# Moving the last two adds of a routed layer across a block boundary

### What is the reference?

```python
def reference(x, ctx, mask, ...):
    x = x + L0_xattn(layernorm(x), ctx, mask)
    x = x + L0_ffn(layernorm(x))
    x = x + L1_xattn(layernorm(x), ctx)
    x = x + L1_ffn(layernorm(x))
    return x

def ffn(x):                               # per token
    topk_w, topk_idx = top_k(softmax(x @ gate_weight.T), 2)
    y = sum over the two experts e of topk_w * (silu(x @ g_e) * (x @ u_e)) @ d_e
    return y + (silu(x @ sg) * (x @ su)) @ sd
```

### Which lines change?

The first layer's `feed_forward` issues 37 of its 39 adds. The last two are issued by GpSimd as the first instructions of its block in the second layer's `prep`, with the same wait for the add before. So that they can be, the list of target rows `row_token` is allocated for the whole program, once for both layers, as `y` already was. The second layer's own adds stay where they are, and so does the wait in `early`.

```diff
@@ -113,7 +113,7 @@
 
 
 def prep(nc, tag, kv_heads, ctx_t, wk, wv, wq_t, wo, gq, gk, mask, a_d, v_d, early, gk_pair, first, s_group,
-         loaded, kept=None):
+         loaded, kept=None, carried=None):
 
 
     normed = mask is None
@@ -415,6 +415,9 @@
 
         @block.gpsimd
         def _(pool):
+            if carried is not None:
+                for k in range(MAX_BLOCKS - CARRIED, MAX_BLOCKS):
+                    carried(pool, k)
             if mask is not None:
 
                 for p in range(2):
@@ -1045,6 +1048,7 @@
 START_ORDER = (1, 2, 3, 0)
 STAGED = 3
 NOTES = 4
+CARRIED = 2
 NOTE_BLOCKS = MAX_BLOCKS // 3
 
 
@@ -1079,8 +1083,15 @@
 assert NOTE_BLOCKS * 3 == MAX_BLOCKS
 
 
+def add_rows(pool, k, x_out, y, row_token, s_add):
+
+    after(pool, s_add, 16 * k)
+    pool.indirect_dma_start(out=x_out, out_offset=bass.IndirectOffsetOnAxis(ap=row_token[:, k:k + 1], axis=0),
+                            in_=y[:, k % 2], in_offset=None, compute_op=ALU.add).then_inc(s_add, 16)
+
+
 def feed_forward(nc, tag, x_in, x_mid, x_out, xn_d, gate_t, sorted_d, gu, dn, ident, s_ident, y, s_add, gate_sb, s_gatew,
-                 s_first, raw, s_kept, ahead):
+                 s_first, raw, s_kept, row_token, ahead):
 
     with ExitStack() as ctx:
         sb, ps, sem = names(ctx, nc, tag)
@@ -1091,7 +1102,6 @@
         sorted_notes = sb("sorted_notes", [P, MAX_BLOCKS, NOTES])
         block_code = sb("block_code", [P, MAX_BLOCKS])
         row_weight = sb("row_weight", [P, MAX_BLOCKS])
-        row_token = sb("row_token", [P, MAX_BLOCKS], I32)
         block_expert = sb("block_expert", [1, MAX_BLOCKS], I32)
         logits = sb("logits", [P, NT, E])
         warm = sb("warm", [P, 1])
@@ -1786,13 +1796,9 @@
                         ap=slot[:, k, m:m + 1], axis=0), in_=staged[:, i], in_offset=None).then_inc(
                             s_scatter[i], 16)
 
-            def add_rows(k):
-
+            def add_result(k):
                 pool.wait_ge(s_ye, k + 1)
-                after(pool, s_add, 16 * k)
-                pool.indirect_dma_start(out=x_out, out_offset=bass.IndirectOffsetOnAxis(
-                    ap=row_token[:, k:k + 1], axis=0), in_=y[:, k % 2], in_offset=None, compute_op=ALU.add).then_inc(
-                        s_add, 16)
+                add_rows(pool, k, x_out, y, row_token, s_add)
 
             for k in range(MAX_BLOCKS):
                 if k == 3:
@@ -1802,9 +1808,9 @@
                         pool.wait_ge(s_store[par], 16 * NT)
                 gu_low(k + 2)
                 if k >= 3:
-                    add_rows(k - 3)
-            for k in range(MAX_BLOCKS - 3, MAX_BLOCKS):
-                add_rows(k)
+                    add_result(k - 3)
+            for k in range(MAX_BLOCKS - 3, MAX_BLOCKS - (CARRIED if ahead is not None else 0)):
+                add_result(k)
             if ahead is None:
                 pool.wait_ge(s_add, 16 * MAX_BLOCKS)
 
@@ -1826,6 +1832,7 @@
         ident = sb("ident", [P, P])
         s_ident = sem("ident")
         y = sb("y", [P, 2, D])
+        row_token = sb("row_token", [P, MAX_BLOCKS], I32)
         s_add = [sem(f"add{i}") for i in range(2)]
         gk_pair = [sb("gq", [P, 1]), sb("gk", [P, 1])]
         s_gk = sem("gk")
@@ -1866,6 +1873,7 @@
                             sp.dma_start(ident[:], ins["ident"]).then_inc(s_ident, 16)
                     prep(nc, f"p{layer}", 8 * (layer + 1), ins["ctx_t"], w("wk"), w("wv"), w("wq_t"), w("wo"), ins["gq"], ins["gk"],
                          mask, a_d, v_d, early, gk_pair, first[layer], s_group[layer], layer == 1,
+                         carried=None if layer == 0 else lambda pool, k: add_rows(pool, k, x3, y, row_token, s_add[0]),
                          kept=None if layer else (a_raw[:].rearrange("p (c n) -> p c n", c=KC),
                                                   v_raw[:].rearrange("p (q n) -> p q n", q=NQ)))
                     attention.enter_context(nc.sbuf_tensor(f"t{layer}_room", [P, KC - 1, 2 * F], F32, side="right"))
@@ -1878,7 +1886,7 @@
                            zero_rows=sorted_d if layer == 0 else None, kept=layer == 0, ahead=ahead)
                 feed_forward(nc, f"m{layer}", x_att, x_mid, x_out, xn_d, w("gate_t"), sorted_d,
                              w("gu"), w("dn"), ident, s_ident, y, s_add[layer], gate_sb, s_gatew,
-                             s_first, raw, s_kept, None if layer else lambda sp: load_group(
+                             s_first, raw, s_kept, row_token, None if layer else lambda sp: load_group(
                                  sp, first[1], ins["ctx_t"], ins["wk1"], ins["wv1"], s_group[1]))
 
 
```

### What does the profiler show before the change?

The page is one execution under the profiler, slowest core; times in us unless marked ns, Lnnn a source line. Parts: engine busy times, 40 slices in busy tenths (PEclk is TensorE's granted clock), DMA queues, the critical chain, the costliest instruction groups (busy, mean ns, idle before and its releaser), DMA issues. The chain is left out here.

```text
span 1886.8 us, 27665 instructions
## 1 busy us (share of the span) xinstructions
PE 1737.1 (92%) x9014; PEld 1506.0 (80%) x9014; DVE 1156.2 (61%) x1769; ACT 863.5 (46%) x1411; POOL 785.9 (42%) x535
## 2 busy tenths in 40 slices
PE   7859999799999999968859999999879999999995
PEld 5547877699989989966537888888779998999995
DVE  2369997335438888856645555555433543888884
ACT  1233332223229999952233232323122322899994
POOL 0034442100337878850025353535310034788884
PEclk9969999899999999999979999999989999999997
DMA  8945641587783444439862212120068678344443
GB/s 258 270 143 165 210 170 70 203 277 255 260 268 71 82 102 80 80 55 339 244 182 100 100 55 101 53 103 28 23 225 268 247 269 259 73 79 79 79 80 45
DMA packets 187811, 285.41 MB, mean 151 GB/s; under 512 B 34690, under 2 KB 80386, under 8 KB 185346
## 3 DMA queue, kind: packets, MB, share of 16 engines
q1 hardware_dynamic: 120418, 191.24, 31.1%
q0 software_dynamic: 16480, 37.37, 10.9%
q10 hardware_dynamic: 50784, 55.19, 9.5%
HBM read 171.96 MB, written 111.26 MB: 150 GB/s over the span
## 5 line engine op out<-in xcount | busy, mean ns | idle before, releaser
L1751 POOL TENSOR_TENSOR m_gu_lo<-m_w_gu,m_gu_hi 128x704 fp32r<-128x704 f32 x162 | 283.5, 1752 | 323.2 <-ACT m_gu_hi L1476 322.7
L97 PE MATMUL m_gu_ps<-m_gu_hi,m_xT 128*128 128x352 f32 (+1 forms) x1136 | 379.4, 334 | 2.1 <-DVE m_xT_lo L1563 2.1
L98 PE MATMUL m_gu_ps<-m_gu_lo,m_xT 128*128 128x352 f32 (+1 forms) x1136 | 368.7, 325 | 0.0
L99 PE MATMUL m_gu_ps<-m_gu_hi,m_xT_lo 128*128 128x352 f32 (+1 forms) x1136 | 368.0, 324 | 0.0
L1476 ACT ACTIVATE m_gu_hi<-m_w_gu 128x704 fp32r (+1 forms) x322 | 254.7, 791 | 29.2 <-PE m_gu_ps L99 21.3
L1575 DVE TENSOR_TENSOR m_gu_lo<-m_w_gu,m_gu_hi 128x704 fp32r<-128x704 f32 x160 | 192.5, 1203 | 59.3 <-ACT m_gu_hi L1476 59.1
L97 PEld LDWEIGHTS m_gu_ps<-m_gu_hi,m_xT 128*128 128x128 f32 x1136 | 215.2, 189 | 8.1 <-DVE m_xT_lo L1563 2.5
L98 PEld LDWEIGHTS m_gu_ps<-m_gu_lo,m_xT 128*128 128x128 f32 x1136 | 215.3, 190 | 5.4
L99 PEld LDWEIGHTS m_gu_ps<-m_gu_hi,m_xT_lo 128*128 128x128 f32 x1136 | 214.4, 189 | 0.0
L97 PE MATMUL m_y_ps<-m_d_hi,m_hT 128*128 128x512 f32 x426 | 168.9, 397 | 11.1 <-DVE m_hT_lo L1593 11.1
L98 PE MATMUL m_y_ps<-m_d_lo,m_hT 128*128 128x512 f32 x426 | 168.3, 395 | 0.0
(11 more groups left out here) (189 smaller groups left out, 3487.7 us busy)
## 6 DMA issues: line engine op xcount, KB each, us to landing
m_w_gu<-in_gu SPq DMA_DIRECT2D x16, 1408.0 KB, 7.6
x<-all_y SPq DMA_DIRECT2D x80, 256.0 KB, 2.2
m_src<-sorted_rows ACTq DMA_DIRECT2D x78, 256.0 KB, 3.5
m_res<-x SPq DMA_DIRECT2D x64, 256.0 KB, 4.4
m_src<-xn ACTq DMA_DIRECT2D x60, 256.0 KB, 5.1
v<-p_v_st SPq DMA_DIRECT2D x56, 256.0 KB, 4.5
a<-p_a_st ACTq DMA_DIRECT2D x56, 256.0 KB, 5.6
a_raw<-a SPq DMA_DIRECT2D x28, 512.0 KB, 6.3
```

Of the source, the lines that this page charges most:

```text
L97: pe.matmul(out, hi_w, hi_x, start=start, stop=False)
L98: pe.matmul(out, hi_w, lo_x, start=False, stop=False)
L99: return pe.matmul(out, lo_w, hi_x, start=False, stop=stop)
L1751: pool.tensor_tensor(gu_lo[:, c, :, 0:F], raw_gu(e, c), gu_hi[:, c, :, 0:F].bitcast(F32), ALU.subtract).then_inc(s_gulo[0], 1)
```

### What were the times without the change?

| | us |
|---|---|
| median of 3 runs | 1888.39 (1885.5 to 1896.14) |
| the profiled execution's own time | 1888.55 |
| its span in the profile | 1886.8 |
| TensorE busy | 1737.1 (92% of the span) |
| VectorE busy | 1156.2 (61%) |
| ScalarE busy | 863.5 (46%) |
| GpSimd busy | 785.9 (42%) |

### What happened to the run time?

The kernel needs nearly the same time, 0.44% less.

| | before, us | after, us |
|---|---|---|
| median of 9 runs each | 1888.87 (1884.07 to 1896.14) | 1881.52 (1870.74 to 1888.98) |
| ratio of after to before | | 0.9956, 95% interval 0.9939 to 0.9973 |
| span of the profiled execution | 1886.8 | 1887.2 |

The kernel became 7.35 us faster by the medians. The profiled execution of after is one of its slowest (1888.98 us), so the two spans hide the gain; it has to be read stretch by stretch, from marks that both traces have.

The account below looks back on a forecast made before the run. The second layer's preparation was taken as bound by transfers, so earlier loads shorten it: -6.87 us at the crossing plus 1 us for SyncE's wait, some -6 us, forecast 1882.5 us, range 1877 to 1889 us (8 in 10).

Parts of the forecast that it names:

- That the adds were on the path: Crossing into the second layer's preparation: engines cross only after GpSimd's last two adds, the last from 842.06 to 843.60 us.
- That 6.87 us would come off: From the last scaling (836.73 us) to the last add's end (843.60 us): 6.87 us leave the path with both adds moved.
- the 7.08 us from the last add's issue to the first load: Crossing, from the last add's issue end (843.60 us) to the preparation's first load (850.68 us): assumed to stay 7.08 us.
- That the adds take 6 to 8 us each beside saturated loads: Second layer's preparation: carried adds run one after the other, 6 to 8 us each, the second landing between 856 and 860.
- That SyncE's stand of 2 to 6 us costs 1 us: SyncE before the second layer's tiles: may wait 2 to 6 us for the adds; queues stay filled, so 1 us charged.
- The sum: Whole kernel: -6.87 us at the crossing plus 1 us given back, some -6 us or 0.3%.
- The rival: Preparation: adds of 12 us or more, SyncE stands some 15 us, queues run dry, 1898 us; no chance of its own.

### Why the prediction held in its sum and missed in two of its terms

**The main cause.** The kernel became 7.35 us faster (1888.87 to 1881.52 us) because the first layer's last two adds no longer stand ahead of the point where all engines meet, and with them moved a DRAIN of GpSimd's queue. This record of 7.8 to 8.0 us follows GpSimd's last indirect add in the layer, and all other engines wait for its end. Before, it began with the last add, 5.33 us behind the last scaling; now it begins 7 us ahead of that scaling's end and runs beside the last product. From the last scaling to the second layer's first load, the crossing, it took 13.95 us before and 1.68 us after. Of the 13.95 us, 5.33 us went by until the last add, which had to wait for the one before it to land, was issued at 842.06 us, and nearly all of the rest was the DRAIN (841.8 to 849.6 us, with the add's own issue until 843.60 us in it). The 1.68 us flatter the change, since the last product ran at a lower clock in its trace and the scaling ended some 1.5 us late. From the issue of the third-last add, which the clock of that product does not move, to the first load it took 19.58 us before and 8.78 us after: 10.80 us less.

**That the adds were on the path: right.** With the list of rows moved and both adds left in place, the kernel took 1894.12 us against 1891.28 us, no gain; with one add carried the crossing fell to 8.31 us, with two to 1.68 us (13.85 and 8.78 us from the third-last add's issue).

**That 6.87 us would come off, with the 7.08 us from the last add's issue to the first load staying: the step that failed.** 12.27 us came off by the prediction's own mark, the scaling's end, and 10.80 us by the third-last add's issue. The 7.08 us were taken for a fixed price of the crossing, but 6.0 of them (843.60 to 849.6 us) were GpSimd's DRAIN, which belongs to GpSimd and overlaps whatever the other engines still do. Made to wait for the last scaling and only then drain, with both adds carried, GpSimd needed 5.70 us more, and the first load came 6.93 us behind the scaling, which is the step as the prediction had it: 12.76 us from the third-last add's issue, 6.82 us less than before. The other 3.98 us are the DRAIN beside the last product. This split rests on one trace of each kernel; in the times the kernel that kept GpSimd is at 0.9960 of before and the change at 0.9956, which does not tell them apart.

**That the adds take 6 to 8 us each beside saturated loads: a little short.** They took 8.0 to 8.8 us in the traces with carried adds; the last two took 4.6 us each before, and the median of all adds was 5.3 us. The page "DMA: Bandwidth & Descriptors" of the Trainium skill, section "Queues, rings and completion order", says that a DMA engine takes turns between the queues that have work for it, one packet at a time. The trace agrees in direction: the same adds took 3.4 to 4.2 us longer to land where the other queues kept the engines' share near 1.

**That SyncE's stand of 2 to 6 us costs 1 us: too small.** It stood 6.8 us in front of the tiles, and the preparation, from its first load to the attention's first load, took 131.51 us against 127.59 us before: 3.92 us given back. A kernel that stood 7.0 us there (both adds carried, GpSimd kept until the last scaling) took 129.66 us. The six kernels in which SyncE did not stand, the one before among them, took 126.09 to 127.59 us: with the query weights issued ahead of that wait it was 126.22 us, and the kernel took 1879.66 us against 1891.28 us. The queues had not run dry: their share stayed at 1.05 to 1.06 through the stand. The loss came later. Between the first stores of the second and of the third group of `v`, one of the two tables that the preparation builds, the two kernels that had stood took 28.00 and 28.14 us, the six others 25.64 to 26.33 us. In that stretch the granted clock of TensorE fell, here in the change in the table by stretches (busy us and count of each engine, then clock, DMA share, GB/s):

```profile
905.36:913.36 8.00, 5.23 (x13) 3.38 (x14) 6.22 (x6) 1.02 (x1) 0.00 (x0) 0.83 0.68 183
```

The kernel with the query weights first, in the stretch just as far behind its first load:

```profile
901.06:909.06 8.00, 6.62 (x26) 4.80 (x27) 5.23 (x5) 2.05 (x2) 0.00 (x0) 1.00 0.65 167
```

Eight matmuls of the same step took 3.23 us there in the change, most of them at the lower level (1.2 GHz), and 1.97 us in the kernel before, at the higher (2.4 GHz); TensorE had stood idle 1.89 and 1.90 us ahead of them. The clock fell at this place in both traces in which SyncE had stood, the change and its variant with GpSimd kept (0.83 and 0.79), and in none of the six others; that the stand causes it was not shown.

**The sum: right, by two errors of opposite sign.** 6.87 us saved were expected and 10.80 us found (12.27 us by the scaling's end); 1 us was charged and 3.92 us found. The forecast balance was -6 us, the trace's -6.88 us (-8.35 us by the scaling's end), the medians' -7.35 us; 1881.52 us lies within 1.0 us of the 1882.5 us forecast and in its range. That it came so near is in part luck. The rival, adds of 12 us or more that starve the queues, did not come about.

**What stays open.** What the DRAIN does in the 5.7 us that it takes behind GpSimd's last work. It is not the landing of the adds, since with all of them awaited it still took 5.86 us, and it does not depend on the add being GpSimd's last instruction, since behind a fill it took 7.73 us, 5.9 of them after the fill. Open too is why the stand costs what it does.

### What carries over to other kernels?

Where engines meet between stages, look at what each of them still does after its last counted instruction: the queue records of the line that ends the stage tell who comes last, and a cost found there belongs to one engine and can be hidden by letting that engine finish early. Work with indirect transfers on GpSimd is best ended well ahead of the other engines' last work: here the DRAIN was over 7.4 to 7.8 us after its last add began to issue, where nothing held GpSimd in between. What is moved behind such a point should not stand in front of loads that don't need it: with the wait for the adds put behind the query weights, the stage behind it was 5.3 us shorter in the trace (126.22 against 131.51 us), and the kernel's ratio to before 0.9939 (0.9916 to 0.9962) beside the change's 0.9956 (0.9939 to 0.9973), which the times do not separate.

### What did the hardware show that was not expected?

GpSimd's DRAIN at the end of a block took 0.04 us where GpSimd had done nothing, 0.38 us behind plain transfers, 0.66 us behind tensor operations, and 5.7 to 8.0 us behind indirect adds; in the second layer's `prep`, behind a carried add and beside saturated loads, 8.4 to 9.1 us. The longer ones begin with the last add's issue and cover it, some 1.5 us. The line that ends `prep` (L123) in the kernel before, then in the change:

```profile
L123 POOLq DRAIN  x1: 40/40/40, 850.6 to 850.6; - x1
```

```profile
L123 POOLq DRAIN  x1: 8714/8714/8714, 854.4 to 854.4; - x1
```

The page "VectorE: DVE Perf Modes" of the Trainium skill, section "The DRAIN you can't avoid", tells of DRAINs of about 12 ns on all five engines that come from the runtime's preamble and postamble. The DRAINs here stand at the ends of blocks inside the kernel: SyncE's at the end of `prep` took 7 ns, GpSimd's behind indirect adds hundreds of times that. The program's own end has one as well: in the kernel before, after the landing of the last add was awaited, GpSimd drained for 5.86 us from 1879.3 us on, and the span ended 1.6 us after that.
